# A graph network on one core: SyncE fetches one gather tile of each lap row by row

**Profiler page.** The page is one execution under the profiler, slowest core; times in us unless marked ns, Lnnn a source line. Parts: engine busy times, 40 slices in busy tenths (PEclk is TensorE's granted clock), DMA queues, the critical chain, the costliest instruction groups (busy, mean ns, idle before and its releaser), DMA issues. The chain is left out here.

```text
span 8135.8 us, 223898 instructions
## 1 busy us (share of the span) xinstructions
PE 4991.8 (61%) x26318; PEld 3994.4 (49%) x26318; DVE 4562.4 (56%) x26678; ACT 4868.9 (60%) x34797; POOL 6001.9 (74%) x6357
## 2 busy tenths in 40 slices
PE   6878888888434434434434434434447888888888
PEld 6767677676433333333323333333335666656665
DVE  5555555555556556556544444444456666666666
ACT  5666666665555555555555555555556666666666
POOL 7777777776677777777777777777766777777775
PEclk9999999999999999999999999999998999999999
DMA  3222222221333333333312222222224555555554
GB/s 88 56 55 55 56 55 56 55 55 46 83 84 85 83 85 85 83 86 85 77 39 41 41 42 41 41 42 41 41 52 123 123 123 123 124 123 125 124 124 106
DMA packets 540564, 621.07 MB, mean 76 GB/s; under 512 B 249597, under 2 KB 425341, under 8 KB 538877
## 3 DMA queue, kind: packets, MB, share of 16 engines
q0 software_dynamic: 199680, 307.11, 19.3%
q1 hardware_dynamic: 339285, 296.64, 12.7%
q10 hardware_dynamic: 112, 4.92, 0.3%
HBM read 583.46 MB, written 24.58 MB: 75 GB/s over the span
## 5 line engine op out<-in xcount | busy, mean ns | idle before, releaser
L852 ACT ACTIVATE cols<-nodes_b 96x1 f32 x16640 | 1994.5, 194 | 1003.9 <-issue 951.7
L852 ACT ACTIVATE cols<-nodes_a 96x1 f32 x16640 | 1991.1, 194 | 979.6 <-issue 976.1
L596 PE MATMUL ps<-hot,msg 128*96 128x64 f32 x9984 | 1616.0, 331 | 1220.6 <-DVE nodes_b L1041 549.1
L596 PEld LDWEIGHTS ps<-hot,msg 128*96 128x96 f32 x9984 | 1491.9, 239 | 1635.4 <-issue 852.2
L523 POOL DMA_INDIRECT gat<-tab_h,idx x1560 | 1501.5, 963 | 485.7 <-issue 475.0
L523 POOL DMA_INDIRECT gat<-tab_x,idx x1560 | 1476.8, 947 | 498.8 <-issue 475.3
L523 POOL DMA_INDIRECT gat<-in_x,idx x1560 | 1479.0, 948 | 486.4 <-issue 472.7
L523 POOL DMA_INDIRECT gat<-tab_a,idx x1560 | 1479.5, 948 | 485.3 <-issue 452.6
L1016 DVE COPY cols<-nodes_b 96x1 f32 x9984 | 1202.2, 150 | 946.7 <-issue 946.2
L1016 DVE COPY cols<-nodes_a 96x1 f32 x9984 | 1201.9, 150 | 729.4 <-issue 727.0
L596 PE MATMUL ps<-hot,gat 128*96 128x64 f32 x3328 | 633.0, 373 | 1177.3 <-DMA gat<-tab_x,idx 895.8
(11 more groups left out here) (134 smaller groups left out, 3871.8 us busy)
## 6 DMA issues: line engine op xcount, KB each, us to landing
attr<-in_attr SPq DMA_DIRECT2D x832, 192.0 KB
drow<-in_dst_rows SPq DMA_DIRECT2D x832, 64.0 KB
attr<-in_attr0T SPq DMA_DIRECT2D x416, 64.0 KB
gat<-in_x,idx POOLq DMA_INDIRECT x1560
gat<-tab_h,idx POOLq DMA_INDIRECT x1560
gat<-tab_x,idx POOLq DMA_INDIRECT x1560
gat<-tab_a,idx POOLq DMA_INDIRECT x1560
bwin<-tab_b SPq DMA_DIRECT2D x832, 24.0 KB
```

The lines of the kernel that those rows point to most:

```text
L596: mm = pe.matmul(ps[b][0:D, 0:WIN], lhs[:, j * D:(j + 1) * D], hot[:, g.slot(4), j * WIN:(j + 1) * WIN], start=(j == 0), stop=(j == J - 1))
L852: ins = act.activation(cols[0:D, column(place):column(place) + 1], XT[l][:, bass.ds(node, 1)], ACT.Identity)
```

**Old kernel.**

- time, median of 3: 8118.63 us (8117.31 to 8122.31)
- profiled execution: 8137.76 us, span 8135.8 us
- GpSimd (POOL) busy: 6001.9 us, 74%
- TensorE (PE) busy: 4991.8 us, 61%
- ScalarE (ACT) busy: 4868.9 us, 60%
- VectorE (DVE) busy: 4562.4 us, 56%
- DMA queue of SyncE (q1): 339285 packets, 296.64 MB, 12.7% of 16 engines
- DMA queue of GpSimd (q0): 199680 packets, 307.11 MB, 19.3%

**Task.**

```python
# layer 0
msg = relu(x[src] + edge_attr_32 @ We + be)
h = x + segment_sum(msg, dst)
h = relu(batchnorm(relu(h @ W1 + b1) @ W2 + b2));  x = layernorm(x + h)
# layer 1
h = gelu(x @ W_pre + b_pre);  z = x + segment_sum(h[src] * edge_attr_96, dst)
x = layernorm(x + z + gelu(gelu(z @ W1 + b1) @ W2 + b2))
# layer 2
pooled = segment_sum(x[src], dst) + (1 + eps) * x
h = relu(batchnorm(relu(pooled @ W1 + b1) @ W2 + b2));  x = layernorm(x + h)
# layer 3
e = (relu(concat(x[src], x[dst]) @ Wm1 + bm1) @ Wm2 + bm2) * edge_attr_96
x = layernorm(x + relu(concat(x, segment_sum(e, dst)) @ Wu1 + bu1) @ Wu2 + bu2)
```

**Patch.** In layers 0 to 2, GpSimd leaves out the last tile of group 14 of each lap. SyncE reads the 128 node numbers of that tile from a list of its own (loaded in two halves, as integers on one partition) into registers, four at a time, and issues one DMA for each row, in 14 portions spread over the lap, into a tile `fetched_rows`. ScalarE waits for all 128 and copies the tile to its place in the gather buffer at step 13 of the lap. Who reads group 14 waits for that copy too. SyncE begins a lap's rows only when those of the lap before have been placed. Layer 3 stays as it was.

```diff
+FETCHED = (0, 1, 2)
+FETCH_GROUP = 14
+FETCH_STEPS = 14
+FETCH_LAG = 6
...
+def rows_fetched(position):
+
+    quads = P // QUAD
+    mine = range(quads * position // FETCH_STEPS, quads * (position + 1) // FETCH_STEPS) if position < FETCH_STEPS else []
+    return [range(QUAD * q, QUAD * (q + 1)) for q in mine]
...
+        fetch_list = sb("fetch_list", [1, P], I32)
+        fetched_rows = sb("fetched_rows", [P, D])
...
         def gathered_value(g, l):
+            if g.slot(SLOTS) == FETCH_GROUP % SLOTS:
+
+                tiles = 2 * J - (l in FETCHED)
+                first = sum(LAPS * (2 * J - (k in FETCHED)) for k in range(l))
+                return g.uses(LAP).value(16 * tiles, 16 * (first + (tiles if g.slot(LAP) == FETCH_GROUP else J)))
...
+            def load_fetch_list(h, group):
+
+                at = slice(h * (P // 2), (h + 1) * (P // 2))
+                sp.dma_start(fetch_list[:, at].rearrange("a (p j) -> a p j", j=1),
+                             a["src_cols"][at, bass.ds(group, 1)].unsqueeze(0), allow_slow_non_contiguous=True
+                             ).then_inc(fetch_listed[h], 16)
+
+            def fetch_rows(l, g):
+                position = g.slot(LAP)
+                if position == 0:
+                    if l and g.i is None and g.const == 0:
+                        sp.wait_ge(stored[0], stored_all(l - 1, 0))
+                        sp.wait_ge(stored[1], stored_all(l - 1, 1))
+                    sp.wait_ge(rows_placed, g.uses(LAP).value(1, fetch_laps(l) + 1))
+                    sp.nop(nofuse=True)
+                table = [a["x"], tab_h1, tab_x2][l]
+                for quad in rows_fetched(position):
+                    if quad.start % (P // 2) == 0:
+                        sp.wait_ge(fetch_listed[quad.start // (P // 2)], g.uses(LAP).value(16, 16 * fetch_laps(l) + 16))
+                        sp.nop(nofuse=True)
+                    _, nodes = nc.values_load_multi_w_load_instructions(
+                        fetch_list[0:1, quad.start:quad.stop], engines=(mybir.EngineType.SP,),
+                        min_val=0, max_val=NP - 1,
+                        skip_runtime_bounds_check_because="src holds node numbers, as the row gathers take them")
+                    for row, node in zip(quad, nodes):
+                        sp.dma_start(fetched_rows[row:row + 1, :], table[bass.ds(node, 1), :]
+                                     ).then_inc(row_fetched[l], 16)
+                for h in range(2):
+                    if position == (FETCH_STEPS // 2, FETCH_STEPS)[h]:
...
+                        load_fetch_list(h, group if last else g.uses(LAP).value(LAP * J, LAP * J + group))
...
                         if c and l in fused and due(l, stage, 5):
                             store_chunk(l, c)
+                        if l in FETCHED and g.back(FETCH_LAG).within(G):
+                            fetch_rows(l, g.back(FETCH_LAG))
...
-            def gather(table, to, indices, done):
-
-                for j in range(J):
+            def gather(table, to, indices, done, tiles=J):
+
+                for j in range(tiles):
...
-                gather(table, q, g.slot(LAP), gathered[q])
+                gather(table, q, g.slot(LAP), gathered[q], J - 1 if fetched(g, l) else J)
...
+                                if fetched(g, l):
+                                    pe.wait_ge(rows_placed, placed_value(g, l))
                                 window_sums(l, g, gat[:, q, :])
...
+            def place_rows(l, g):
+
+                act.wait_ge(row_fetched[l], g.uses(LAP).value(16 * P, 16 * P))
+                act.wait_ge(window_added, g.uses(LAP).value(LAP, l * G + FETCH_GROUP + 1))
+                act.activation(gat[:, FETCH_GROUP % SLOTS, (J - 1) * D:J * D], fetched_rows[:, :], ACT.Identity
+                               ).then_inc(rows_placed, 1)
...
                             write_rows(l, g)
+                        if l in FETCHED and g.within(G) and g.slot(LAP) == LAP - AHEAD:
+                            place_rows(l, g)
...
+                            if l < 2 and fetched(s, l):
+                                dve.wait_ge(rows_placed, placed_value(s, l))
```

More of the change, by code:

```diff
@@ L251, in build @@
         rows_made = sem("rows_made")
+        fetch_listed = [sem(f"fetch_listed{h}") for h in range(2)]
+        row_fetched = [sem(f"row_fetched{l}") for l in range(3)]
+        rows_placed = sem("rows_placed")
         row_loaded = [sem(f"row_loaded{q}") for q in range(ROWSLOTS)]
@@ L352, in lap_value, with fetched, fetch_laps, placed_value @@
             return g.uses(LAP).value(per, per * (l * LAPS + plus))
+        def fetched(g, l):
+            return l in FETCHED and g.slot(LAP) == FETCH_GROUP
+        def fetch_laps(l):
+            return LAPS * sum(k < l for k in FETCHED)
+        def placed_value(g, l):
+            return g.uses(LAP).value(1, fetch_laps(l) + 2)
         def gathered_value(g, l):
+            if g.slot(SLOTS) == FETCH_GROUP % SLOTS:
+                tiles = 2 * J - (l in FETCHED)
+                first = sum(LAPS * (2 * J - (k in FETCHED)) for k in range(l))
+                return g.uses(LAP).value(16 * tiles, 16 * (first + (tiles if g.slot(LAP) == FETCH_GROUP else J)))
             if g.slot(SLOTS) == SLOTS - 1:
@@ L387, in load_list @@
                                  a["src_cols"][rows, bass.ds(group, J)].unsqueeze(0)).then_inc(list_loaded[h], 16)
+            def load_fetch_list(h, group):
[25 more added lines that the diff above has]
+                    if position == (FETCH_STEPS // 2, FETCH_STEPS)[h]:
+                        last = g.i is None and g.const // LAP == LAPS - 1
+                        if last and l == FETCHED[-1]:
+                            continue
+                        group = FETCH_GROUP * J + J - 1
+                        load_fetch_list(h, group if last else g.uses(LAP).value(LAP * J, LAP * J + group))
             def load_attributes(l, g, early=False):
@@ L412, in _ @@
                 load_attributes(0, Step(g), True)
+            for h in range(2):
+                load_fetch_list(h, FETCH_GROUP * J + J - 1)
             sp.wait_ge(prep_done, 1)
@@ L989, in _ @@
                                (n_ready, PRIME), (r_ready, PRIME), (tx_ready, PRIME), (xc_ready, PRIME),
-                               (tab_ready, PRIME), (cols_used, 1), (act_copied, 2), (dve_copied, 2)]:
+                               (tab_ready, PRIME), (cols_used, 1), (act_copied, 2), (dve_copied, 2),
+                               (rows_placed, 1)]:
                 dve.sem_inc(primed, by)
```

**Predicted.** The prediction took SyncE's issue work to set the pace in layers 0 to 2, 84 us a lap (77 in layer 2) against 76 us: 52 x 8 + 26 x 1, about 440 us more, for 8,560 us, range 8,015 to 9,150.

**Effect.** The kernel now needs 21.4% more time.

The changed kernel takes 9861.92 us (9859.98 to 9864.81) against 8120.47 us (8117.31 to 8126.22) for the kernel before. The ratio is 1.2145, with a 95% interval of 1.213 to 1.2159: slower by 21%, where 8,560 us was forecast in a range that ended at 9,150 us.

A forecast was written before the change was run, and what follows sets the result against it.

The forecast's parts named there:

- The step that failed: SyncE in layers 0 to 2: some 84 us of work a lap, 77 in layer 2, against GpSimd's 76 us.
- GpSimd sets the pace, and a gather is worth 1.27 us: Layers 0 to 2 before the change: 60 gathers make a 76 us lap; 78 removed at 1.27 us save 99 us.
- SyncE becomes the slowest: Layers 0 to 2 after the change: SyncE's 84 us lap sets the pace, for 8,560 us; slower 0.56.
- The rival: SyncE's queue: a row at 0.25 us gives a lap near 68 us, GpSimd stays slowest, 8,020 us; faster 0.38.
- The price of a row: SyncE's single-row transfers: at least 0.41 us each (333 ns plus 46 + 29 ns register work), 128 make 52 us.
- The price of a load: SyncE's 32 loads of four node numbers: at least 268 ns plus about 0.2 us register work, 14 us together.
- SyncE's own work: SyncE in layers 0 and 1: attribute and index transfers 7 us, four lists and two new ones 5 us a lap.
- The ring of waits: SyncE's waits for windows that depend on its own rows: no term in the prediction, which summed only its work.
- Layer 2: Without attributes SyncE needs some 77 us a lap against 76 us, so 26 x 1 us more.

**Why the forecast had the direction right and the size wrong.**

**The main cause.** SyncE, which mostly waited before, became the slowest engine of layers 0 to 2. Its sequencer needs 93.7 us a lap in layer 1, against the 76.0 us that GpSimd's 60 gathers took. 71.7 us of it are the 128 single-row transfers and 32 loads of four node numbers. On top of that SyncE waited 8.0 us a lap for windows that waited for its own rows. Three runs show that it is the sequencer's work. With one transfer for each four rows, the bytes, loads and waits being the same, the kernel took 8109.96 us where the changed one took 9861.92 us. With the node numbers loaded once a layer and all 128 transfers kept, it took 8180.49 us. (Both fetch other rows than the edges ask for.) With the rows issued and used by nobody, and all 60 gathers made by GpSimd, it still took 9201.76 us.

**The step that failed.** The forecast gave SyncE 84 us a lap in layers 0 and 1 and 77 us in layer 2, as work without a pause. Its work was 91.9, 93.7 and 83.6 us in layers 0, 1 and 2, and it waited 9.7, 8.0 and 6.1 us a lap besides. Over 26 laps the work that was mis-sized makes 629 us and the waits that were left out 619 us; another 52 us come from taking 76 us for GpSimd's lap in layers 0 and 2, where it was 75.0. With the 440 us of the forecast that is 1,740 us, and 1,741 us were measured. Either of the two larger errors by itself carries 8,560 us just past the 9,150 us at which the range ended.

**GpSimd sets the pace, and a gather is worth 1.27 us: right.** The forecast took one gather of each lap at 78 x 1.27 = 99 us. With the gathers taken away and no rows fetched the kernel took 8042.02 us against 8152.48 us, 110 us or 1.3% less; the interval of that ratio is 95 to 121 us. The change was to save these 1.27 us in each lap and made the laps of layers 0 and 1 some 26 us longer.

**SyncE becomes the slowest: right.** That was the likeliest case of the forecast. The rival, a single row far cheaper than 333 ns, was half right and didn't save it. A row takes 228 ns, even less than the 0.25 us that the rival asked for, but the lap near 68 us that was to follow from it came out at 93.7 us: the loads and SyncE's other work ate what this gave.

**The price of a row: too high.** 0.41 us was called a floor, taken from transfers over many partitions (333 ns and 75 ns of register work). Without loads between them the rows follow each other at 0.32 us, 41 us a lap in place of 52 us. The cost of a form that a kernel doesn't have was read from forms that it has, and called a bound, which it wasn't.

**The price of a load: too low by half.** 0.44 us was put down for the load of four numbers, from a load of one number at 268 ns and 0.2 us of register work (which make 0.47 us and 15 us a lap, not 14). It costs 0.95 us: the TENSOR_LOAD of four takes 553 ns, and 0.4 us more of sequencer work goes with the four values and the addresses made of them. That is 30 us a lap in place of 14 us, the largest error of a single term. The errors in rows and loads nearly cancel to 71.7 us against 66 us.

**SyncE's own work: too low by nearly half.** 12 us a lap were counted for its attributes, indices and lists, 78 us with rows and loads; 84 us were taken on account of slower forms. 93.7 - 71.7 = 22 us is what it has. A step spends 0.66 us around its one attribute transfer (5.14 us less two times 2.24 us), not 0.41 us, and the branch back at the end of a lap holds the sequencer for another 3 us (the chain has `4032.01 2.78 issue` there). The transfers and their register work were added, where the distances between their starts should have been. The kernel before already showed more than 12 us. What its SyncE waited for in 2230 to 3980 us, 23 laps of layer 1:
```profile
SPq L398 <- DVE nodes_b L1041: 1005.7, 275, 5.2
SPq L375 <- DVE nodes_b L1041: 394.5, 46, 10.3
```
That leaves (1750 - 1400.2) / 23 = 15.2 us of work a lap, without the two new lists.

**The ring of waits: missing.** The sum had SyncE running without a pause. In the changed kernel the last row of a lap is issued three steps ahead of the point where SyncE waits for that lap's last group, and that group comes behind the one that needs the row. So SyncE stood still for 8.0 us a lap in layer 1 until the row had landed, ScalarE had copied it, and two groups had been summed. With the rows issued two steps earlier and nothing else changed, these waits vanished, a lap of layer 1 fell from 101.7 to 93.8 us, and the kernel took 9288.3 us. That is 574 us of the loss, from a term that the forecast put at nothing. The range would have been passed without it too, by 138 us.

**Layer 2: too low.** One microsecond a lap was expected, 14.7 us came. Layer 2 has no attribute transfers, but the same 71.7 us of rows and loads. Its lap of 89.7 us holds 6.1 us of waits and 83.6 us of work, 6.6 us more than the 77 us of the forecast.

**The DMA engines weren't the limit.** Their busy share over layer 1 fell from 0.35 to 0.27 while 3,328 transfers were added to the layer. The Trainium skill, "DMA: Bandwidth & Descriptors", section "Rules for kernel authors", says that transfers of all issuing engines run on the same 16 DMA engines and that spreading them over issuers saves issue time of a sequencer only. The traces agree: what was moved was issue time, 1.27 us of GpSimd for a tile against 71.7 us of SyncE. The same section advises to make one large transfer of many small ones; the run with a quarter of the transfers, 1,752 us faster at the same bytes, agrees.

**What to carry to other kernels.**

Before work goes to an idle engine, add up its sequencer's time for one period with the distances between starts of instructions, register loads and waits included, and compare it with the period. A gather by index that one instruction does in 1.27 us cost 128 transfers and 32 register loads in another queue, 56 times as much. Then look for the ring: where an engine issues something that a later wait of its own depends on, leave enough steps between the two.

**What was not expected of the hardware.**

- SyncE's queue was held by one transfer for times that don't go by its bytes: 228 ns for one row of 384 bytes, 333 ns for 128 rows of 1.5 KB, 751 ns for a few dozen rows of 16 bytes into one partition, 600 ns for 64 single numbers into one partition.
- Four register values and the addresses made of them cost 0.95 us of SyncE's sequencer, of which only 0.55 us is the load instruction.
- In the profiled execution of the kernel with 59 gathers and no rows fetched, the granted TensorE clock was at the lower level of 1.2 GHz for about half of the span (mean 0.736). It fell at the start of layer 1, about 2,050 us; TensorE was busy for 83 of the 100 us ahead of that and for 51 of the 150 us behind it. Its time, 8037.64 us, is the lowest of its four; the three others with means of 0.98 took 8039.0, 8045.03 and 8048.98 us. The changed kernel took 9859.98 us at a mean of 0.729, against 9861.02 to 9864.81 us at 0.983. The page's row of the granted clock, in 40 slices, shows layers 1 and 2 at half:
```profile
PEclk9999999999555555555555555555568999999999
```
  Where GpSimd or SyncE set the pace, half of TensorE's clock cost nothing that the time shows.
- Layer 3, with the same code in every run, lasted 1,954.0 us before, 1,953.2 us after the change and 1,950.3 us with the removal alone, but 2,032.9 us with one transfer for four rows and 2,078.5 us with the loads once a layer. In 1,500 us of it the run with four rows had a granted clock of 0.90 in place of 0.92, VectorE waited 66.7 us for the window rows (`bwin`) in place of 13.4 us, and GpSimd 66.3 us for TensorE in place of 17.1 us. What begins it is open. It took 79 us of the first of these runs' gain, so even a fetch that fits into SyncE's lap gained only 0.2% here.
